# Attention over 1024 positions: ScalarE's normalising gathers into block order, VectorE's transposes read contiguous blocks

## What was changed

`normalise` reads `probs` in the order in which the block transposes take it (neighbouring elements of an inner run are four float32, 16 bytes, apart) and writes them contiguously into a new buffer `by_block` of two halves. `turn` reads its 32x32 blocks from `by_block`, where a run of 32 is contiguous; before, it read `probs` at the 16-byte step itself. The transposes' output, the elements moved, and all waits stay as they were.

```diff
+        by_block = sb("by_block", [P, 2, N])
...
             def normalise(b, s):
                 act.wait_ge(inv_done, b * T + s + 1)
-                act.activation(probs[:, s % 2, :], probs[:, s % 2, :], ACT.Copy,
+                act.activation(by_block[:, s % 2, :].rearrange("p (q t r) -> p q t r", q=QUADS, r=Q32),
+                               probs[:, s % 2, :].rearrange("p (t r q) -> p q t r", q=QUADS, r=Q32), ACT.Copy,
                                scale=row_inv[:, s % 2:s % 2 + 1]).then_inc(normed, 1)
...
                 dve.transpose(blocks[:, slot, :, :, at],
-                              probs[:, s % 2, :].rearrange("p (t r q) -> p q t r", q=QUADS, r=Q32)).then_inc(turned, 1)
+                              by_block[:, s % 2, :].rearrange("p (q t r) -> p q t r", q=QUADS, r=Q32)).then_inc(turned, 1)
```

## The computation

```python
xf = _gn(x).reshape(b, c, n)                    # b=32, c=256, n=1024
q = einsum('oc,bcn->bon', Wq, xf) + bq          # k and v likewise, with Wk, bk and Wv, bv
content_content = einsum('bci,bcj->bij', q, k)
rel = (rel_h + rel_w).reshape(c, n)
content_position = einsum('cp,bcj->bpj', rel, q)
attention = softmax(content_content + content_position, axis=-1)
out = x + einsum('bcj,bij->bci', v, attention)
```

## The kernel as it stood

| what | value |
|---|---|
| median of 3 runs | 1848.22 us (1847.96 to 1849.0) |
| the profiled execution: its own time | 1847.88 us |
| its span | 1846.1 us, mean granted TensorE clock 0.992 |
| TensorE matmul busy | 1796.6 us, 97% |
| VectorE busy | 1626.4 us, 88% |
| ScalarE busy | 1099.7 us, 60% |
| GpSimd busy | 587.2 us, 32% |
| transfers of turned blocks | 512, median 4.7 us from issue to landing |
| 900 to 1130 us of the span | PE 227.36, DVE 206.47, ACT 140.32 of 230.00 us busy |

### One profiled run, no edit

How to read it: one execution, slowest core, us unless ns; L and a number is a source line. 1 busy time by engine, 2 the same in 40 slices (tenths; PEclk the granted TensorE clock), 3 DMA queues, 4 the chain that set the end, 5 groups by cost and what they waited for, 6 DMA issues and landing times.

```text
span 1846.1 us, 25253 instructions
## 1 busy us (share of the span) xinstructions
PE 1796.6 (97%) x8660; PEld 1507.7 (82%) x8660; DVE 1626.4 (88%) x1623; ACT 1099.7 (60%) x1411; POOL 587.2 (32%) x287
## 2 busy tenths in 40 slices
PE   6799999999999999999999999999999999999998
PEld 5688888888888888888888888888888888888887
DVE  7888899888898888998888998889988888988876
ACT  3556656656656666566565656665665656666653
POOL 2133332333323333323333233333233332333310
PEclk8899999999999999999999999999999999999999
DMA  2544454454455454545544554545455445545445
GB/s 67 134 126 126 113 144 129 127 148 120 116 133 146 131 128 117 141 125 131 149 126 106 137 147 125 133 117 137 125 135 149 125 105 140 142 125 137 121 108 125
DMA packets 121061, 236.06 MB, mean 128 GB/s; under 512 B 14032, under 2 KB 14800, under 8 KB 121040
## 3 DMA queue, kind: packets, MB, share of 16 engines
q1 hardware_dynamic: 119952, 235.19, 49.9%
q10 hardware_dynamic: 1088, 0.59, 0.1%
HBM read 67.96 MB, written 33.55 MB: 55 GB/s over the span
## 4 chain that ended last, share of the span: by engine, by line
issue 60%; POOL 27%; DVE 7%; ACT 2%; PE 2%; DMA 1%; SPq 1%; POOLq 0%; DVEq 0%; ACTq 0%
POOL front L876 8%; POOL u_lo L887 8%; POOL rstd L872 4%; POOL z_lo L880 4%; POOL front L868 3%; DVE blocks L707 2%; DVE pt_lo L697 1%; ACT pt_hi L524 1%; ACT probs L535 1%; DVE neg_max L712 1%; DMA pt_raw<-blocks 1%; SPq L237 1%; ACT probs L530 0%; DVE resid L723 0%; DVE u_sum L675 0%
## 5 line engine op out<-in xcount | busy, mean ns | idle before, releaser
L707 DVE STREAM_TRANSPOSE blocks<-probs 128x1024 f32<-128x1024 f32 x256 | 516.6, 2018 | 90.5 <-ACT probs L535 88.6
L887 POOL TENSOR_TENSOR u_lo<-u_sum,u_hi 128x512 fp32r<-128x512 f32 x124 | 160.7, 1296 | 856.8 <-ACT u_hi L504 856.8
L697 DVE TENSOR_TENSOR pt_lo<-pt_raw,pt_hi 128x1024 fp32r<-128x1024 f32 x252 | 343.9, 1365 | 96.5 <-ACT pt_hi L524 96.5
L406 PE MATMUL sums<-pt_hi,v_hi 128*128 128x512 f32 x1008 | 396.2, 393 | 24.2 <-DVE resid L723 19.6
L408 PE MATMUL sums<-pt_hi,v_lo 128*128 128x512 f32 x1008 | 393.2, 390 | 0.0
L407 PE MATMUL sums<-pt_lo,v_hi 128*128 128x512 f32 x1008 | 393.0, 390 | 0.0
L530 ACT ACTIVATE probs<-scores,neg_max 128x1024 f32<-128x1024 f32 x256 | 282.5, 1104 | 143.5 <-DVE neg_max L712 143.4
L535 ACT ACTIVATE probs<-probs,row_inv 128x1024 f32<-128x1024 f32 x256 | 295.2, 1153 | 99.2 <-DVE row_inv L717 99.2
L384 PE MATMUL scores<-z_hi,u_hi 128*128 128x512 f32 x1024 | 321.0, 395 | 0.5 <-DVE u_lo L683 0.4
L384 PE MATMUL scores<-z_lo,u_hi 128*128 128x512 f32 x1024 | 317.0, 391 | 0.0
L384 PE MATMUL scores<-z_hi,u_lo 128*128 128x512 f32 x1024 | 316.5, 390 | 0.0
(11 more groups left out here) (65 smaller groups left out, 2288.6 us busy)
## 6 DMA issues: line engine op xcount, KB each, us to landing
pt_raw<-blocks SPq DMA_DIRECT2D x512, 256.0 KB, 4.7
resid<-in_x SPq DMA_DIRECT2D x64, 512.0 KB, 5.5
out<-resid SPq DMA_DIRECT2D x63, 512.0 KB, 5.1
front<-in_x SPq DMA_DIRECT2D x31, 1024.0 KB, 8.0
front<-in_x SPq DMA_DIRECT2D x2, 512.0 KB, 3.8
out<-resid SPq DMA_DIRECT2D x4, 128.0 KB, 2.0
wq_sb<-in_L_conv_Wq ACTq DMA_DIRECT2D x1, 256.0 KB, 3.2
wk_sb<-in_L_conv_Wk ACTq DMA_DIRECT2D x1, 256.0 KB, 4.0
```

Of the source, the lines that this page charges most:

```text
L406: pe.matmul(sums[:, c, :], v_hi[:, t, w], pt_hi[:, slot, j, :], start=(t == 0), stop=False)
L697: dve.tensor_tensor(lo, of_tiles(pt_raw[:, h], 2 * quarter), hi.bitcast(F32), ALU.subtract).then_inc(pt_lo_done, 1)
L707: dve.transpose(blocks[:, slot, :, :, at], probs[:, s % 2, :].rearrange("p (t r q) -> p q t r", q=QUADS, r=Q32)).then_inc(turned, 1)
L887: pool.tensor_tensor(u_lo[:, m, at], u_sum[:, c % 2, :], u_hi[:, m, at].bitcast(F32), ALU.subtract).then_inc(u_ready, 1)
```

## On the chip

Change in run time: +0.25%.

| | before | changed |
|---|---|---|
| median of 20 runs | 1848.53 us (1846.0 to 1850.56) | 1853.03 us (1851.69 to 1854.31) |
| ratio to before, 95% interval | | 1.0025 (1.0018 to 1.0031) |
| span of the profiled execution | 1846.1 us | 1850.5 us |
| mean granted TensorE clock | 0.992 | 0.993 |

The account below looks back on a forecast made before the run. TensorE was taken as the bound, with VectorE close behind; recovering 13 us of its 19.6 + 2.3 us of waits gave 1848.2 - 13 = 1835 us, 8 times in 10 between 1824 and 1855 us.

Parts of the forecast that it names:

- The stepped read costs both engines: 16-byte-step read: contiguous transpose 1.14 us instead of 2018 ns on VectorE; normalising about 2.0 us instead of 1153 ns on ScalarE.
- TensorE bounds the kernel: Matmuls follow without a gap in nearly every step; TensorE waits mainly for VectorE's read-out of the sums, 19.6 us.
- A longer normalising and a shorter transpose cancel: Where the transpose waits for normalising, no net gain; with other VectorE work in between, the whole 0.88 us is gained.
- 10 to 20 us of the waits for the read-out are recovered: TensorE's waits, 19.6 + 2.3 us, shrink by 10 to 20 us because VectorE reaches the read-outs of the sums earlier.
- the 13 us of the forecast: Likeliest saving of TensorE's waits for the whole kernel, 1848.2 to 1835 us.
- The gain is capped near 22 us: TensorE's own pace limits what the whole kernel can gain to near 22 us.
- The way to the other side: Transpose stays at 2 us, ScalarE slows by about 0.9 us: 38 us more, 1886 us; slower by over 0.2%: 0.18.
- a third: Share of VectorE's 0.9 us delay on 128 of 256 tiles that perhaps reaches TensorE, 38 us in all.

## Afterwards

### Why the prediction was wrong

**The main cause.** The time did not fall (it rose by 4.5 us, from 1848.5 to 1853.0 us), because VectorE and ScalarE hand each tile to and fro in one chain that TensorE practically never holds up, and the change shortens one link of it (the transpose) by 0.77 us and lengthens another (the normalising) by 0.99 us. VectorE's transposes lost 197.7 us in all and its idle time in front of them, waiting for ScalarE, grew by 187.6 us. In six of the eight steps of an image the longer link wins (0.16 to 0.31 us lost in each), in two the shorter transpose does (0.54 and 0.60 us gained), which sums to a loss of 0.1 us an image. What shows that it is ScalarE's stepped read that takes the gain away: with that read alone made contiguous, so that both read contiguously, the kernel took 1813.6 us instead of 1853.0 us.

**The stepped read costs both engines: right.** I put a transpose with contiguous blocks at 1.14 us and it took 1.25 us; a normalising with the step at 2.0 us and it took 2.14 us. Both misses are of 0.1 us a tile, both to the bad side. The Trainium skill (SBUF — State Buffer, section "SBUF: two separate sides") says that an access that crosses to a new 16-byte line pays a penalty; the runs agree for a 16-byte step, with 2.02 against 1.25 us on VectorE and 2.14 against 1.15 us on ScalarE. No run tried another step.

**"TensorE bounds the kernel": the step that failed.** I read a TensorE that is 97% busy with 19.6 us of waits as the bound, and VectorE as an engine close behind it with its own slack. In fact VectorE's row maximum waited for scores once in the whole run, for 0.9 us, and from 116 to 1720 us none of the waits listed for VectorE or ScalarE ends with TensorE, in either kernel. The chain paced both kernels, at 56.28 and 56.38 us an image, and TensorE only at 55.28 us, once both reads were contiguous and the row maximum waited 149.5 us for scores. An engine that is 88% busy with the rest spent in waits for one partner is a link of a chain, not an engine with 12% to spare.

**"A longer normalising and a shorter transpose cancel": not quite, and in more steps than I had.** With 0.88 us less and 0.85 us more the two would have cancelled. With 0.77 and 0.99 us each such step loses 0.2 us. And I counted half of the tiles as such. The waits in front of the transposes went from 87 to 193 of 256: work of 1.2 to 1.4 us (the read-out, the centring, `z_lo`) covers a normalising of 1.15 us but not one of 2.14 us. That is the mis-sized term. Only the 2.27 us reductions still cover it, and not all of it: with the normalising of just those two steps contiguous the kernel took 1837.4 us, 16 us less than changed.

**"10 to 20 us of the waits for the read-out are recovered": they were, and were worth nothing.** The 19.6 us went to nil and 24.5 us of waits for `z_lo` appeared, because in step 4 the longer normalising delays `z_hi` and with it GpSimd's `z_lo`. TensorE's wait looks like the culprit, and is not the price: no wait of VectorE or ScalarE from 116 to 1720 us ends with TensorE, so what TensorE waits does not get back to the chain. With `z_hi` moved ahead of the exponential the wait shrank to 3.5 us and the kernel took 1853.9 us, which by itself would not settle it, since in that run VectorE's own `z_lo` was held up by 1.7 us an image by GpSimd's. The late `z_lo` does cost something by another way: GpSimd now runs it into VectorE's split of the turned blocks in step 5, which grew from 1.23 to 1.45 us, and the reciprocal behind it starts about 0.2 us an image later. That estimate is larger than the net loss of 0.1 us an image. So without this collision the change might have come out a few us faster instead of slower; no run took it away alone, and this stays open. It doesn't bring back the 13 us of the forecast. A faster engine in front of a slower chain waits somewhere; which wait it is says where the two meet.

**"The gain is capped near 22 us": wrong.** With both reads contiguous the span fell by 34.4 us (1846.1 to 1811.7), of which 29.0 us in the 29 images in the middle, at a granted clock of 1.00 in both kernels. There TensorE's idle time fell from 19.6 us to nil, and its busy time from 1612.5 to 1603.1 us for nearly the same number of matmuls (7783 and 7775). I read the 9 us as time that it had been held up and that was booked as busy, which no run isolates; either way its idle time told too little.

**The way to the other side.** I gave it to a transpose that would not speed up, with a third of the delay reaching TensorE, 1886 us. The transpose did speed up, and the time still ended slower, by the way in which I had the two cancel. How far off "a third" was is shown by the kernel in which both reads are stepped: 2063.4 us. With 0.78 us more on each transpose of the changed kernel, 200 us in all, the time rose by 210 us, some of it by a new collision with GpSimd.

### What to carry to other kernels

Ask of the fullest engine whether its producer or consumer ever waits for it: one row of waits (here, the row maximum waiting for scores) tells a bound from an engine that is merely full, and a chain of two engines is priced by the distance between the same instruction of successive tiles, not by either engine's busy share. Work moved from one link to the next of such a chain is worth the difference of the two, and cover from other work counts only up to its own length: list for each step what covers the longer link, at its new length. Expect a step that is gained to shift everything behind it against the engines outside the chain, and look for what it will then collide with.

### What the runs showed of the hardware that was not expected

VectorE's subtraction with two inputs in SBUF, 1.2 us alone, is held up when it starts while a GpSimd instruction on SBUF is running, and ends about 1.1 us after GpSimd's end: 2.92 us against GpSimd's `z_lo` (changed kernel with ScalarE's rounding `z_hi` moved ahead of the exponential of step 4), 3.15 us against the same (kernel before with the same move), 2.19 us against GpSimd's scaling of the next image (changed kernel with step 2 normalising contiguously). It also happens in the kernel before: 123 splits of turned blocks start inside GpSimd's `u_lo`, mostly last 1.47 us, and end 1.07 to 1.10 us after it. The Trainium skill (SBUF — State Buffer, section "SBUF: two separate sides") calls it an exclusive lock on a port pair that the two engines share, which a VectorE operation with two SBUF inputs contends for against a GpSimd operation that reads SBUF; the three cases and the 123 agree. Moving one ScalarE instruction by less than a step cost the kernel before 38 us in this way, and it took back 0.75 of the 0.96 us that the contiguous normalising of step 2 had gained.
